# Two transformer layers: layer 1's first weight split and first projection moved into the end of layer 0

## The chip, the cores and the metric

The kernel runs on one core of one Trainium2 chip. The metric is the device time in microseconds (us) of one execution. The engines are named TensorE (PE in the profile), VectorE (DVE), ScalarE (ACT), GpSimd (POOL) and SyncE (SP); SyncE issues all transfers here.

## The reference

Eight sequences of 256 tokens with 512 features pass through two layers. Each layer is attention, an addition of its input, a layer norm, a feed-forward part, again an addition and a layer norm.

- Layer 0: attention with 32 query heads and 8 key/value heads of 16 features; feed-forward is one 512 x 512 product plus eight LoRA experts of rank 16, weighted by a sparsemax over router logits.
- Layer 1: attention with 32 query heads and 8 key/value heads of 128 features, rotary position encoding, causal mask; feed-forward 512 to 2048 to 512 with GELU.

```
q = (x @ wq).reshape(B, T, H, HD)      # layer 1: H = 32, HD = 128
k = (x @ wk).reshape(B, T, KV, HD)     # KV = 8
q = q * cos + _rotate_half(q) * sin
scores = einsum('bhtd,bhsd->bhts', q, k) / sqrt(HD)
att = softmax(where(mask, scores, -inf))
out = einsum('bhts,bhsd->bhtd', att, v) @ wo
```

## The kernel before, in words

**Split products.** All large products are done with two halves of each operand: a high half that is the value rounded to the matmul's format (ScalarE copies it, `ACT.Copy`) and a low half, the value minus the high half (VectorE or GpSimd subtracts it). `product` (line 22) makes three matmuls of it: high x high, high x low, low x high (lines 24 to 26). In the profile the three stand as L24, L25, L26.

**Stages.** `two_layers` calls `layer0`, `attention1` and `ffn1`, one after the other. Each opens its own block, with one program for each engine; between two blocks all engines meet in a barrier (L43 in the profile). Semaphores order the engines within a block. Data for layer 1 goes through DRAM: the output of layer 0 (`x2`), and its transpose in high and low halves (`x2T_hi`, `x2T_lo`).

**Layer 0** runs over eight batches (one sequence each). `batch(b, heads, tails)` has 16 steps, one for each pair of heads; in them the engines also do the projections of the next batch (`heads`) and the output projection, layer norms and feed-forward of the batch before (`tails`). The last batch (7) has no next one, so its steps hold less. Behind it comes `epilogue(7)`, the tail: turn (transpose) the attention's outputs, multiply by Wo (`attention_rows`), add and normalise on VectorE with a power on GpSimd (`rescale`), turn x1 (`turn_x1`), LoRA product (`lora_down`), base product (`base`), sparsemax on VectorE, `lora_up`, add and normalise, turn x2 (`turn_x2`), split it and store it. In this tail each engine mostly waits for another, since there is no other batch to work on. `epilogue` exists once for each engine, and the order in it is written out by hand.

**What is loaded early.** SyncE loads layer 1's first key and value weights and its rotary tables into `stage` and others during layer 0's first batch (`later`, semaphore `later_in`), and near the start of the last batch the transposed first sequence (into `early`) and the first query weights (into `rows`) (`last`, `last_in`).

**Layer 1's attention** runs over 8 groups of one key/value head and four query heads, and in each over 8 batches: 64 steps. A step n on TensorE is `scores(n - 1)`, `project(n)`, `turn(n - 1)`, `rows(n - 2)`, `values(n - 1)`. `project` is 24 matmuls of 256 columns for keys and values into PSUM bank 2 (`KVB`) and 48 for queries into banks 0 and 1 (`Q0`). ScalarE takes the values out (`projected`, L1432), VectorE rotates keys and queries out of the banks (L1532 to L1534), GpSimd adds the two parts (L1242, L1640), ScalarE makes the high half (L1436, L1440), GpSimd the low one (L1244, L1642). The very first query rotation's second half is added and split by VectorE. Before the loop of steps stands the start: ScalarE and VectorE and GpSimd split the weights of group 0 (L1390, L1236), then TensorE does `project(0, 0, 0)` with nothing else to do beside it, then waits for the transposed second sequence (`xt_in[1]`). SyncE's transfers at the start of this block are: wait until all of `x2T` is stored, then the transposed second sequence (high and low, 512 KB each), the output weights of group 0, the third sequence, the residual `Y` (4 MB), the other sequences, and the first feed-forward weights.

**PSUM and SBUF.** Each of the three stages has its own name for the whole PSUM (`l0_bank`, `a1_bank`, `f1_bank`). In layer 0 banks 0 and 1 hold scores, 2 and 3 the turned probabilities, 4 the weighted values, 5 to 7 the rest. `Qs` are two SBUF tiles of layer 0 of 2048 columns each, in which the rotated queries are stacked for their turn.

## Time and profile before

| | |
|---|---|
| median of 3 runs | 2257.12 us (2256.89 to 2257.73) |
| the profiled execution's own time | 2256.7 us |
| its span, first to last instruction | 2254.9 us |
| TensorE busy | 2152.6 us, 95% of the span |
| VectorE busy | 1516.2 us, 67% |
| ScalarE busy | 1094.7 us, 49% |
| GpSimd busy | 791.8 us, 35% |
| granted TensorE clock, mean | 0.981 of full speed |

The granted clock is 1.0 at 2.4 GHz and 0.5 at 1.2 GHz. A duration is that of one instruction (or of a merged group of them, marked x4 and the like). Matmuls overlap, so the distance between two starts tells more than a duration. The idle time in brackets is that of the engine just before the instruction, and the name behind the arrow is what ended it. The transposes are matmuls as well and stand in the profile with `ident` as one operand.

### The profile page before, as it was taken

What the parts mean: (1) busy time and instruction counts of PE and PEld (TensorE: products, weight loads), DVE (VectorE), ACT (ScalarE), POOL (GpSimd) and SP (SyncE); (2) the same over time, 40 slices, a digit from 0 to 9 for tenths busy, and PEclk for the clock granted to TensorE, in tenths of its full rate; (3) what the DMA queues carried; (4) which work ended last, traced back from release to release, by engine and by line L of the source; (5) the groups of instructions that cost most, each with busy time, mean ns of one, the idle gap of its engine ahead of it and who ended that gap; (6) DMA issues with size and microseconds to landing.
All of it is one profiled execution on the core that took longest, in us unless ns stands there. A gap on an engine that the chain in (4) does not pass through costs nothing. (4 is left out here: it accounts for less than half of the span.)

```text
span 2254.9 us, 45032 instructions
## 1 busy us (share of the span) xinstructions
PE 2152.6 (95%) x14656; PEld 1890.3 (84%) x14656; DVE 1516.2 (67%) x4834; ACT 1094.7 (49%) x2782; POOL 791.8 (35%) x620
## 2 busy tenths in 40 slices
PE   5799999987799999999999999999999998999998
PEld 4577777765799999999999999999999996888886
DVE  5466666664578777777777778777777896333336
ACT  4877787873344444444445434445344443222222
POOL 2444443422334433434434434335334334101011
PEclk7899999998899999999999999999999999999999
DMA  2110011121700100000000000000000000000001
GB/s 89 57 41 18 37 47 47 37 75 38 294 0 0 48 0 19 28 0 19 28 0 19 28 0 19 28 0 22 24 0 19 0 0 29 19 28 28 19 19 74
DMA packets 19832, 73.05 MB, mean 32 GB/s; under 512 B 2624, under 2 KB 3136, under 8 KB 17600
## 3 DMA queue, kind: packets, MB, share of 16 engines
q1 hardware_dynamic: 19776, 72.36, 9.0%
q8 instruction: 28, 0.46, 0.1%
q14 instruction: 28, 0.23, 0.0%
HBM read 55.57 MB, written 16.78 MB: 32 GB/s over the span
## 5 line engine op out<-in xcount | busy, mean ns | idle before, releaser
L1440 ACT ACTIVATE a_q_hi<-kept_rows 128x512 fp32r<-128x512 f32 x128 | 81.2, 634 | 403.0 <-POOL kept_rows L1242 400.9
L1427 ACT ACTIVATE kept_rows<-kept_rows,a_nmax 128x128 f32<-128x128 f32 (+1 forms) x512 | 226.9, 445 | 66.1 <-DVE a_nmax L1514 64.7
L26 PE MATMUL a_bank<-a_XT_hi,a_Wq_lo 128*128 (+1 forms) x896 | 253.6, 283 | 0.0
L24 PE MATMUL a_bank<-a_XT_hi,a_Wq_hi 128*128 (+1 forms) x896 | 253.6, 283 | 0.0
L25 PE MATMUL a_bank<-a_XT_lo,a_Wq_hi 128*128 (+1 forms) x896 | 253.6, 283 | 0.0
L825 DVE CUSTOM_DVE_ANT_0 l_p<-l_bank,kept_mask 128x256 f32<-128x256 f32 (+1 forms) x512 | 152.0, 353 | 141.0 <-issue 86.6
L1242 POOL TENSOR_TENSOR kept_rows<-kept_rows,a_tmp 128x512 f32<-128x512 f32 x127 | 164.3, 1294 | 191.5 <-DVE a_tmp L1534 191.5
L24 PE MATMUL a_bank<-a_Wo_hi,a_o_hi 128*128 128x512 f32 x512 | 205.5, 401 | 1.1 <-DVE a_o_lo L1492 1.1
L1640 POOL TENSOR_TENSOR a_k<-a_k,a_tmp 128x256 f32<-128x256 f32 x64 | 47.1, 737 | 453.4 <-DVE a_tmp L1534 453.4
L26 PE MATMUL a_bank<-a_Wo_hi,a_o_lo 128*128 128x512 f32 x512 | 199.8, 390 | 0.0
L25 PE MATMUL a_bank<-a_Wo_lo,a_o_hi 128*128 128x512 f32 x512 | 199.4, 390 | 0.0
L1244 POOL TENSOR_TENSOR a_q_lo<-kept_rows,a_q_hi 128x512 fp32r<-128x512 f32 x127 | 164.3, 1294 | 94.6 <-ACT a_q_hi L1440 94.6
L618 ACT ACTIVATE l_p<-l_p,l_nmax 128x256 f32<-128x256 f32 (+1 forms) x512 | 190.5, 449 | 11.8 <-DVE l_nmax L825 11.0
L1525 DVE TENSOR_SCALAR kept_rows<-kept_rows,a_rinv 128x128 f32<-128x128 f32 (+1 forms) x512 | 169.5, 389 | 4.5
L26 PEld LDWEIGHTS a_bank<-a_XT_hi,a_Wq_lo 128*128 128x128 f32 x896 | 172.0, 192 | 0.0
L25 PEld LDWEIGHTS a_bank<-a_XT_lo,a_Wq_hi 128*128 128x128 f32 x896 | 172.0, 192 | 0.0
L24 PEld LDWEIGHTS a_bank<-a_XT_hi,a_Wq_hi 128*128 128x128 f32 x896 | 172.0, 192 | 0.0
L1928 DVE TENSOR_TENSOR f_h_lo<-f_h,f_h_hi 128x512 fp32r<-128x512 f32 x64 | 47.3, 779 | 175.4 <-ACT f_h_hi L1847 175.2
L1514 DVE CUSTOM_DVE_ANT_0 kept_rows<-a_bank,kept_mask 128x128 f32<-128x128 f32 (+1 forms) x512 | 151.1, 351 | 1.3 <-PE a_bank L26 1.3
L1492 DVE TENSOR_TENSOR a_o_lo<-a_bank,a_o_hi 128x512 fp32r<-128x512 f32 x128 | 88.2, 689 | 94.1 <-ACT a_o_hi L1415 83.0
L1555 DVE TENSOR_TENSOR a_pT_lo<-a_bank,a_pT_hi 128x512 fp32r<-128x512 f32 x192 | 120.6, 683 | 26.6 <-ACT a_pT_hi L1447 26.5
L1835 ACT ACTIVATE f_h<-f_bank,f_b 128x512 f32<-128x512 f32 x64 | 43.2, 685 | 159.4 <-PE f_bank L26 146.4
(268 smaller groups left out, 6589.9 us busy)
## 6 DMA issues: line engine op xcount, KB each, us to landing
kept_stage<-w_attn SPq DMA_DIRECT2D x7, 1536.0 KB, 6.1
kept_stage<-w_attn SPq DMA_DIRECT2D x8, 1024.0 KB, 4.9
kept_raw<-w_ffn SPq DMA_DIRECT2D x8, 513.0 KB, 3.5
kept_rows<-xT SPq DMA_DIRECT2D x8, 512.0 KB, 5.5
l_X<-x SPq DMA_DIRECT2D x8, 512.0 KB, 3.9
x<-l_X SPq DMA_DIRECT2D x16, 256.0 KB, 2.0
x2T_hi<-kept_stage SPq DMA_DIRECT2D x8, 512.0 KB, 4.3
x2T_lo<-kept_stage SPq DMA_DIRECT2D x8, 512.0 KB, 5.1
```

The lines of the kernel that those rows point to most:

```text
L24: pe.matmul(out, w[0], x[0], start=first, stop=False)
L25: pe.matmul(out, w[0], x[1], start=False, stop=False)
L26: return pe.matmul(out, w[1], x[0], start=False, stop=last)
L618: act.activation(t, t, ACT.Exp, bias=nmax[:, st, j:j + 1], scale=-1.0).then_inc(exp_done, 1)
L825: dve.tensor_tensor_reduce(t, src, msk, -SCALE, BIG, ALU.add, ALU.min, nmax[:, st, j:j + 1]).then_inc(masked, 1)
L1242: eng.tensor_tensor(q32[:, hs, :], q32[:, hs, :], tmp[:, hs, :], ALU.add).then_inc(q_rot, 1)
L1244: eng.tensor_tensor(q[1][:, hs, :], q32[:, hs, :], q[0][:, hs, :].bitcast(F32), ALU.subtract).then_inc(q_lo, 1)
L1427: act.activation(t, t, ACT.Exp, bias=nmax[:, j:j + 1], scale=-1.0, accum_out=rsum[:, j:j + 1]).then_inc(exp_done, 1)
L1492: dve.tensor_tensor(dst, bank[:, Q0 + i, :].rearrange("p (h s) -> p h s", h=2), o[0][:, 2 * i:2 * i + 2, :].bitcast(F32), ALU.subtract).th ...
L1514: dve.tensor_tensor_reduce(t, src, msk, -SCALE, BIG, ALU.add, ALU.min, nmax[:, j:j + 1]).then_inc(masked, 1)
L1525: dve.tensor_scalar(t, t, rinv[:, half * HG + h:half * HG + h + 1], None, ALU.mult).then_inc(p_ready, 1)
L1555: dve.tensor_tensor(pT[1][:, c], bank[:, S0 + i, :], pT[0][:, c].bitcast(F32), ALU.subtract).then_inc(pT_lo, 1)
```

## The change

The weight tiles of layer 1's group (`Wk1`, `Wv1`, `Wq1`, high and low) and one PSUM tensor `bank` are now made in `two_layers` and handed to the stages. Layer 0's two `Qs` tiles become views of the two halves of `Wq1`.

In layer 0's last batch, ScalarE copies the high halves of Wk and Wv behind step 4, and those of Wq in two pieces behind steps 7 and 10; GpSimd subtracts the low halves in its steps 5 (keys and values), 11 and 12 (queries). In the tail TensorE does the projection of layer 1's first step in six pieces of 12 matmuls: keys between the two turns of the outputs, values behind the second one, the first query head behind the attention rows, the second between the two turns of x1, the third and the fourth behind `lora_up`. It waits for the low halves, for the early loads, and for banks 2 and 0 to be read for the last time.

In layer 1 the splits of group 0 and `project(0, 0, 0)` are gone, and the semaphores' counts are one lower. SyncE no longer waits for the low half of group 0's keys and values before it loads the output weights.

```diff
@@ layer0
-        Qs = tuple(sb(f"Qs{t}", [P, H, 2, 2, HD], F32R) for t in range(TT))
+        Qs = tuple(Wq1[t][:].rearrange("p k (h a c d) -> p (k h) a c d", a=2, c=2, d=HD) for t in range(TT))
@@ layer0, TensorE
+            def project_next(w, c, out):
+                for kt in range(KT):
+                    product(pe, out, halves(w, slice(None), kt, tok(c)), (early[:, 0, kt], early[:, 1, kt]), kt == 0, kt == KT - 1)
             def epilogue(m):
                 turn_outputs(m, 0)
+                wait(pe, last_in, 16 * len(last))
+                wait(pe, kv1_lo, 1)
+                wait(pe, pT_done, NP * B)
+                project_next(Wk1, 0, bank[:, 2, 0:S])
                 turn_outputs(m, 1)
+                project_next(Wv1, 0, bank[:, 2, S:])
                 attention_rows(m, 0, 0)
                 attention_rows(m, 0, 1)
                 attention_rows(m, 1, 0)
                 attention_rows(m, 1, 1)
+                wait(pe, masked, 4 * NP * B)
+                wait(pe, q1_lo, 2)
+                project_next(Wq1, 0, bank[:, 0, 0:S])
                 turn_x1(m, 0)
+                project_next(Wq1, 1, bank[:, 0, S:])
                 turn_x1(m, 1)
                 lora_down(m)
...
                 lora_up(m, 1)
+                project_next(Wq1, 2, bank[:, 1, 0:S])
+                project_next(Wq1, 3, bank[:, 1, S:])
                 turn_x2(m, 0)
                 turn_x2(m, 1)
@@ layer0, ScalarE
+            def split_next_keys():
+                wait(act, later_in, 16 * len(later))
+                for i, w in enumerate((Wk1, Wv1)):
+                    ins = act.activation(w[0][:].rearrange("p k c -> p (k c)"), later[0][0][:, i * KT * P:(i + 1) * KT * P], ACT.Copy)
+                ins.then_inc(kv1_hi, 1)
+            def split_next_queries(i):
+                wait(act, last_in, 16 * len(last))
+                wait(act, q_turned, 8 * B)
+                act.activation(Wq1[0][:, 2 * i:2 * i + 2], last[2][0].rearrange("p (k c) -> p k c", k=KT)[:, 2 * i:2 * i + 2],
+                               ACT.Copy).then_inc(q1_hi, 1)
...
+                    if i == 4 and not heads:
+                        split_next_keys()
+                    if i in (7, 10) and not heads:
+                        split_next_queries((7, 10).index(i))
@@ layer0, GpSimd
...
+                    if i == 5 and not heads:
+                        split_next_keys()
+                    if i in (11, 12) and not heads:
+                        split_next_queries(i - 11)
@@ attention1, SyncE
                 if b == 1:
-                    sp.wait_ge(wkv_lo, 1)
                     sp.dma_start(raw[:, 0:QO], wa[:, 0, KV + QO:]).then_inc(raw_in, 16)
@@ attention1, TensorE
-            project(0, 0, 0)
             pe.wait_ge(xt_in[1], 32)
             step(1, 1, 0, 0)
@@ attention1, ScalarE
-            split_qkv(0, first=True)
             projected(0), keys(0), queries(0, 0), queries(0, 1)
@@ attention1, VectorE
-            dve.wait_ge(w_hi, 1)
-            for part in kv_parts:
-                ins = low_half(dve, part, 0)
-            ins.then_inc(wkv_lo, 1)
-            split_wq(0)
             keys(0), queries(0, 0), queries(0, 1)
```

## Rows read from the trace of the kernel before

**Rows 1.** The page's 40 slices: TensorE's busy share in tenths.

```profile
PE   5799999987799999999999999999999998999998
```

**Rows 2.** Timeline, start of layer 1: start, duration, instruction, [idle before, releaser].

```profile
567.83 0.63 ACT L1390 ACTIVATE a_Wk_hi<-kept_stage 128x512 fp32r<-128x512 f32 x1 [2.10 <-PEq L43]
...
570.36 0.58 PE L24 MATMUL a_bank<-kept_early,a_Wk_hi 128*128 128x256 f32 x1 [5.27 <-DVE a_Wv_lo L1236]
...
571.23 0.43 SPq L1251 DMA_DIRECT2D a_XT_lo<-x2T_lo  x1
...
575.13 0.38 ACT L1432 ACTIVATE a_vT<-a_bank 128x256 f32<-128x256 f32 x1 [4.26 <-PE a_bank L26]
...
577.98 0.69 DVE L1532 TENSOR_TENSOR kept_rows<-a_bank,kept_cos 128x512 f32<-128x512 f32 x1 [1.13 <-PE a_bank L26]
...
583.46 0.69 DVE L1242 TENSOR_TENSOR kept_rows<-kept_rows,a_tmp 128x512 f32<-128x512 f32 x1 [0.55 <-POOL a_q_lo L1244]
...
585.69 2.05 PE L1311 MATMUL a_bank<-a_k,kept_rows 128*128 128x128 f32 x8 [4.69 <-DVE a_q_lo L1244]
```

**Rows 3.** Timeline of TensorE in the tail of layer 0, same columns.

```profile
531.90 0.63 PE L348 MATMUL l_bank<-kept_ident,l_Oat 128*128 128x128 f32 x4 [1.50 <-DVE l_OT_lo L870]
...
533.94 0.80 PE L24 MATMUL l_bank<-l_Wo_hi,l_OT_hi 128*128 128x512 f32 x1 [1.41 <-DVE l_OT_lo L870]
...
540.02 0.39 PE L26 MATMUL l_bank<-l_Wo_hi,l_OT_lo 128*128 128x512 f32 x1
...
542.11 0.40 PE L26 MATMUL l_bank<-l_Wo_hi,l_OT_lo 128*128 128x512 f32 x1
...
544.88 0.66 PE L373 MATMUL l_bank<-kept_ident,l_X 128*128 128x128 f32 x4 [2.37 <-DVE l_X L863]
...
545.87 0.66 PE L373 MATMUL l_bank<-kept_ident,l_X 128*128 128x128 f32 x4 [0.33 <-DVE l_X L863]
...
547.70 4.00 PE L382 MATMUL l_bank<-l_Lr,l_x1T 128*128 128x136 f32 x16 [1.18 <-ACT l_x1T L636]
...
551.34 0.79 PE L24 MATMUL l_bank<-l_Wb_hi,l_x1T_hi 128*128 128x512 f32 x1
...
556.65 0.38 PE L401 MATMUL l_bank<-kept_ident,l_hw 128*128 128x128 f32 x2
...
562.99 0.66 PE L416 MATMUL l_bank<-kept_ident,l_X 128*128 128x128 f32 x4 [3.16 <-DVE l_X L863]
...
563.98 1.11 PE L416 MATMUL l_bank<-kept_ident,l_X 128*128 128x128 f32 x4 [0.33 <-DVE l_X L863]
```

**Rows 4.** Stretches: length; busy time (instructions) per engine; granted clock; DMA share, GB/s.

```profile
533.00:534.00 1.00, 0.06 (x1) 0.06 (x1) 0.69 (x1) 0.17 (x1) 0.00 (x0) 0.55 0.99 406
...
546.00:547.00 1.00, 0.53 (x4) 0.29 (x4) 0.00 (x0) 1.00 (x3) 1.00 (x1) 0.87 0.00 0
```

**Rows 5.** Timeline, last batch of layer 0, and one subtraction of layer 1.

```profile
498.79 1.49 ACT L618 ACTIVATE l_p<-l_p,l_nmax 128x256 f32<-128x256 f32 x4 [0.70 <-DVE l_nmax L825]
...
503.88 1.27 POOL L1075 TENSOR_TENSOR l_x1T_lo<-l_x1T,l_x1T_hi 128x512 fp32r<-128x512 f32 x1 [3.21 <-ACT l_x1T_hi L636]
...
524.29 0.55 POOL L1068 TENSOR_TENSOR l_rstd<-l_veps,l_mhalf 128x1 f32<-128x1 f32 x1 [11.15 <-DVE l_veps L858]
...
570.96 2.72 POOL L1236 TENSOR_TENSOR a_Wq_lo<-kept_rows,a_Wq_hi 128x1024 fp32r<-128x1024 f32 x1 [3.04 <-ACT a_Wq_hi L1390]
```

**Rows 6.** Tile of the first batch's input: duration min/median/max, first and last start.

```profile
L24 PE MATMUL a_bank<-kept_early,a_Wq_hi x16: 277/280/285, 574.9 to 580.3; 128*128 128x256 f32 x16
```

**Rows 7.** Timeline of TensorE in the last batch, at 2.4 GHz.

```profile
505.40 2.12 PE L382 MATMUL l_bank<-l_Lr,l_x1T 128*128 128x136 f32 x16
...
507.47 0.64 PE L325 MATMUL l_bank<-l_pT,l_V 128*32 128x256 f32 x8
```

**Rows 8.** DMA issues: count, KB, us from issue to landing.

```profile
a_XT_lo<-x2T_lo SPq DMA_DIRECT2D x1, 512.0 KB, 4.5
...
kept_Y<-x SPq DMA_DIRECT2D x1, 4096.0 KB, 18.6
```

More of the change, by code:

```diff
@@ L33, in layer0 @@
 def layer0(nc, xT_in, x_in_t, w_qkv, w_o, w_base, w_lr, w_lb, b_base_row, b_router_row, cos_t, sin_t, mask_t, ident_t,
-           inv_k, x2, x2T_hi, x2T_lo, stage, mask, ident, later, early, rows, last, x2T_stored):
+           inv_k, x2, x2T_hi, x2T_lo, stage, mask, ident, later, early, rows, last, x2T_stored, Wk1, Wv1, Wq1, bank):
     H, G, HD, E, R = 32, 8, 16, 8, 16
@@ L1093, in split_late, with split_next_keys, split_next_queries @@
                 pool.tensor_tensor(dst, src, hi.bitcast(F32), ALU.subtract).then_inc(w_lo, 1)
+            def split_next_keys():
+                wait(pool, kv1_hi, 1)
+                for i, w in enumerate((Wk1, Wv1)):
+                    ins = pool.tensor_tensor(w[1][:].rearrange("p k c -> p (k c)"), later[0][0][:, i * KT * P:(i + 1) * KT * P],
+                                             w[0][:].rearrange("p k c -> p (k c)").bitcast(F32), ALU.subtract)
+                ins.then_inc(kv1_lo, 1)
+            def split_next_queries(i):
+                wait(pool, q1_hi, i + 1)
+                pool.tensor_tensor(Wq1[1][:, 2 * i:2 * i + 2], last[2][0].rearrange("p (k c) -> p k c", k=KT)[:, 2 * i:2 * i + 2],
+                                   Wq1[0][:, 2 * i:2 * i + 2].bitcast(F32), ALU.subtract).then_inc(q1_lo, 1)
             def batch(b, heads, tails):
@@ L1229, in staged @@
         def staged(part, g):
-            if part in q_parts_of and isinstance(g, int) and g == 0:
-                return rows_t[:, part[2] - KV:part[3] - KV]
             return raw[:, part[2]:part[3]]
@@ L1271, in project @@
             def project(n, b, g):
-                pe.wait_ge(wkv_lo, g + 1)
+                if not isinstance(g, int):
+                    pe.wait_ge(wkv_lo, g)
                 def xT(kt):
@@ L1286, in project @@
                 mm.then_inc(kv_done, 1)
-                pe.wait_ge(wq0_lo, g + 1)
-                pe.wait_ge(wq1_lo, g + 1)
+                if not isinstance(g, int):
+                    pe.wait_ge(wq0_lo, g)
+                    pe.wait_ge(wq1_lo, g)
                 for h in range(HG):
@@ L1390, in high_half, with split_qkv @@
                 return act.activation(flat(0, part), staged(part, g), ACT.Copy)
-            def split_qkv(g, first=False):
-                if not first:
-                    act.wait_ge(kv_done, B * g)
-                    act.wait_ge(raw_in, 32 * g)
+            def split_qkv(g):
+                act.wait_ge(kv_done, B * g - 1)
+                act.wait_ge(raw_in, 32 * g)
                 for part in kv_parts:
@@ L1398, in split_qkv @@
                 ins.then_inc(w_hi, 1)
-                if not first:
-                    act.wait_ge(q_done, 2 * B * g)
+                act.wait_ge(q_done, 2 * B * g - 2)
                 for part in q_parts_of:
@@ L1646, in split_qkv @@
             def split_qkv(g):
-                if not isinstance(g, int) or g > 0:
-                    pool.wait_ge(w_hi, 4 * g + 1)
-                    for part in kv_parts:
-                        ins = low_half(pool, part, g)
-                    ins.then_inc(wkv_lo, 1)
-                pool.wait_ge(w_hi, 4 * g + 3)
+                pool.wait_ge(w_hi, 4 * g - 2)
+                for part in kv_parts:
+                    ins = low_half(pool, part, g)
+                ins.then_inc(wkv_lo, 1)
+                pool.wait_ge(w_hi, 4 * g)
                 low_half(pool, q_parts_of[1], g).then_inc(wq1_lo, 1)
             def split_wo(g):
-                pool.wait_ge(w_hi, 4 * g + 4)
+                pool.wait_ge(w_hi, 4 * g + 1)
                 low_half(pool, o_part, g).then_inc(wo_lo, 1)
             def group(g):
-                split_qkv(g)
+                if not isinstance(g, int):
+                    split_qkv(g)
                 step(g * B)
@@ L1685, in _, with ffn1 @@
             rescale(B - 3)
-def ffn1(nc, w_ffn, ident, raw1, b2, out, Y):
+def ffn1(nc, w_ffn, ident, raw1, b2, out, Y, bank):
     G, FT, C = 8, 2, 4
@@ L2020, in two_layers @@
         early = sb("early", [P, 2, KT, S], F32R)
+        bank = ctx.enter_context(nc.psum_tensor("bank", [P, 8, D], F32))
+        Wk1, Wv1, Wq1 = (tuple(sb(f"{name}_{half}", [P, KT, n], F32R) for half in ("hi", "lo")) for name, n in (("Wk1", P), ("Wv1", P), ("Wq1", D)))
         rows = sb("rows", [P, KT * S + 3 * D])
@@ L2029, in two_layers @@
                ins["b_router"], ins["cos0"], ins["sin0"], ins["mask"], ins["ident"], ins["inv_k"], x2, x2T_hi, x2T_lo,
-               stage, mask, ident, later, early, rows, last, x2T_stored)
+               stage, mask, ident, later, early, rows, last, x2T_stored, Wk1, Wv1, Wq1, bank)
         Y, raw1, b2 = sb("Y", [P, NT, D]), sb("raw1", [P, 2 * KT * P + 2]), sb("b2", [P, D])
         attention1(nc, x2.rearrange("p b t d -> p (b t) d"), x2T_hi, x2T_lo, ins["w_attn1"], ins["w_ffn1"], ins["b2"],
-                   cos1, sin1, mask, ident, stage, early, rows, raw1, b2, Y, x2T_stored)
-        ffn1(nc, ins["w_ffn1"], ident, raw1, b2, out.rearrange("b (t p) d -> p (b t) d", p=P), Y)
+                   cos1, sin1, mask, ident, stage, early, rows, raw1, b2, Y, x2T_stored, Wk1, Wv1, Wq1, bank)
+        ffn1(nc, ins["w_ffn1"], ident, raw1, b2, out.rearrange("b (t p) d -> p (b t) d", p=P), Y, bank)
 def kernel(**inputs):
```

26 lines of the change are left out of this document (12 added, 14 removed).

## The prediction

> **What bounds the kernel now.** I began with the page. Its row of TensorE in 40 slices stands at 9 tenths nearly everywhere after the start and dips to 7 in the tenth and eleventh slice [rows 1]; at 56.4 us a slice that is 507 to 620 us, the end of layer 0 and the start of layer 1's attention. Elsewhere the change touches nothing, and there the engine has no gap to give. So the question is what orders these 50 us, and I went to the timeline of that stretch, engine by engine.
>
> The start of layer 1's attention is a chain with nothing beside it [rows 2]. The barrier between the two layers ends at 567.8. ScalarE copies the first high halves, VectorE and GpSimd subtract the low ones, and TensorE starts only at 570.36, after 5.27 us of idleness that the low half of Wv ends. It projects 24 keys-and-values matmuls, and at 575.13 ScalarE can take the values out. VectorE rotates the keys, then stands still 1.13 us until the first query bank is projected (577.98). From there rotation, GpSimd's sum, ScalarE's high half and the low half follow each other, and at 585.69, after 4.69 us of idleness, TensorE begins the scores.
>
> The tail of layer 0 is a second chain, TensorE in turn with the others [rows 3]: it waits 1.50 us before the second turn of outputs, 1.41 before the attention rows, 2.37 and 0.33 before the two turns of x1, 3.16 before the first turn of x2. In this tail the granted clock falls twice: from 2.4 to 1.2 GHz in the microsecond at 533 and again in that at 546 [rows 4], each time after a stretch in which the engine had mostly waited.
>
> **The change part by part.**
>
> *Splits in the last batch.* ScalarE gets two 512-wide copies at step 4 and one 1024-wide copy each at steps 7 and 10. A 512-wide one takes 0.63 [rows 2], a 1024-wide one by that at most 1.3. At step 7 ScalarE already idles 0.70 on VectorE [rows 5], so the copy makes it late by at most 0.6, ahead of transposes for which TensorE, behind its own queue, is late anyway. I count 0 (bounds 0 and 1 for all three places: each could cost its own overhang once). GpSimd gets two subtractions of 512 and two of 1024 columns. Of 1024 columns one takes 2.72 [rows 5], so the first pair takes about 2.7 and the second 5.4. The first pair lies in an idle stretch of 3.21 before the low half of x1, the second in one of 11.15 before a rescale [rows 5]. Cost 0; without cover it would be 8.1. The loads they wait for are issued before the last batch's first steps, and SP issues nothing more for it, so its queue isn't moved. The queries' halves take over the two tiles of stacked queries, free once the last batch's turns are done, long before. No transfer moves in time except as layer 1 moves; SP loses one wait in layer 1 (on the low half of Wk and Wv) that was over before it reached it.
>
> *The projection's pieces in the tail.* There are 72 matmuls of 256 columns, in six pieces of 12. In the profile 16 of one line, each third in turn, start between 574.9 and 580.3 [rows 6]: 5.4 / 45 = 0.12 each at 2.4 GHz, so 1.4 per piece, and twice that less a little at 1.2 GHz (2.56). I take the pieces in order.
> - Keys, before the second turn of outputs: the gap is 1.50. Fits at 2.4 GHz, which is granted until 533.5. Cost 0; at 1.2 GHz 1.1.
> - Values, before the attention rows: gap 1.41. Cost 0; at 1.2 GHz 1.2.
> - First queries, before the first turn of x1: gap 2.37, cost 0.
> - Second queries stand between the two turns of x1, where the gap is 0.33 and the second tile of X is already normalised. This one costs: 1.4 - 0.33, less the little that the turn leaves, 0.9. Behind it wait the second turn of x1, ScalarE's two copies, and with them the LoRA product, so 0.9 goes on the path; at 1.2 GHz 2.1.
> - Third and fourth, before the turns of x2: 2.8 in a gap of 3.16, cost 0; at 1.2 GHz 5.1 - 3.16 = 1.9.
>
> *What the clock gives back.* The two gaps ahead of the attention rows are now filled, so the fall at 533 should not come. Of the 24 starts of the attention rows the first 14 steps (533.94 to 540.02) take 6.08, the last 9 (to 542.11) 2.09, that is 0.232 each [rows 3]. All at 0.232 makes 14 x 0.232 = 3.25: 2.8 saved. The second fall, at 546, followed an idle stretch of 2.37 and two short turns. With two pieces of queries there, the longest pauses left are 2.37 - 1.4 = 1.0 us and the 1.18 before the LoRA product [rows 3], and I take it that the clock holds. Then the LoRA product, from 547.70 to 551.34 = 3.64, takes what it takes in the last batch at 2.4 GHz, 505.40 to 507.47 = 2.07 [rows 3, 7]: 1.6 saved. The 18 base matmuls from 551.34 to 556.65 = 5.31 take 18 x 0.232 = 4.2: 1.1 saved. The sparse routing on VectorE, beside them, is no longer than they are. The second turn of x2 ran at 1.2 GHz for 1.11, against 0.66 for the first: 0.4 saved, and it is on the way to the barrier. Bounds of the whole clock term: 0 if it falls where it did, 5.9 as summed.
>
> Tail: 0.9 - 2.8 - 1.6 - 1.1 - 0.4 = -5.0.
>
> *The start of layer 1.* Without splits and projection, ScalarE takes the values out at 567.83 instead of 575.13. From there to the first queries' rotation it was 2.85, of which 1.13 was the wait for TensorE [rows 2]: now 1.72, so 569.55. From 577.98 to TensorE's scores it was 7.71, and I keep that whole: the second queries' rotation waited for TensorE as well, but it was over 0.55 before VectorE had GpSimd's low half to go on (583.46), so it wasn't on the path. Scores start at 569.55 + 7.71 = 577.26 against 585.69: 8.4 saved. Is the path then really free? TensorE waits for the second batch's transposed input before anything else. Its low half is issued at 571.23 and lands 4.5 later, at 575.7 [rows 2, 8]: 1.5 before it is needed. This issue hangs on the last stores of layer 0 and moves with the barrier, so the margin stays. The residual (4 MB) is issued within 2 us behind it and lands 18.6 after its issue [rows 8], near 592, and VectorE asks for it only at the end of the first step, some 18 us after the scores start: again enough. What is late next is thus the same rotation chain, now on its own. Bounds for this part: 8.4, less up to 2 if the landing is late; and since TensorE now stands idle some 12 us before the scores, its first microseconds there run at 1.2 GHz as now, with plus or minus 0.7 by where the clock rises.
>
> Sum: -5.0 - 8.4 = -13.4. The profiled execution took 2256.7 with a span of 2254.9, so 2243.3 by it. The median of the three runs shown is 2257.12, 0.4 above it: 2243.7.
>
> **The rivals.**
>
> *The clock falls again after the turns of x1.* For it: the stretch from the end of the first queries' piece to the LoRA product still holds two pauses and eight transposes. Against: the two falls in the tail came after more waiting than that. The LoRA product and the first base matmuls then keep their present times: 1.6 + 1.1 = 2.7 less saved, -10.7, 2246.4.
> The Trainium skill's page "TensorE: Matmul & The Clock Gate", in the section on the PE-mode transpose, says that transposes don't count as activity for the clock in the way other matmuls do. By that rule this rival is the likely case, and the time would be this one. The rows here don't decide it: the fall at 546 came after 2.37 us of idleness and after transposes, and either could be its cause.
>
> *The clock falls at 533 all the same.* Then the whole clock term is gone and the tail costs 0.9: -7.5, 2249.6. For it: the pieces are short, and before them TensorE waits on the last outputs of the batch. Against: the fall came after some 2.9 us of waiting, which are just what is filled.
>
> *A transfer takes the place.* If the second batch's input lands 3 us later than now, TensorE starts 1.5 late: 2245.2; inside the forecast's own range, it would show as idleness that a DMA ends.
>
> *Slower than before: the pieces run at 1.2 GHz throughout.* If the tail never leaves 1.2 GHz, the delays are 1.1 + 1.2 + 2.1 + 1.9 = 6.3, and what runs at 2.4 GHz now doubles: 9 steps of the attention rows and about 25 later ones of 512 columns, 34 x 0.20 = 6.8. Together 13.1 against the 8.4 of the start: +4.7, 2261.8. It decides as soon as these delays exceed 8.4. Against it: the clock stands at 2.4 GHz when the tail begins, and each piece makes the engine busier than now.
>
> *It doesn't do what it says.* A copy or a subtraction in the last batch isn't covered, and the batch ends later by up to 9: then -4 or so, 2253, near no change. GpSimd's gaps are larger than the work, so I give it little.
>
> **How the numbers follow.** Forecast as summed 0.52, within 2242 to 2245.5; clock falling after x1 0.22; clock falling at 533 0.12; late transfer 0.04; uncovered splits 0.06; slower 0.04. The likeliest is 2243.7. The range from 2241.5 to 2250 takes in both clock cases and leaves out about 0.15. What a measurement of this kernel can tell from no change is about 0.2%, 4.5 us. Below 2252.6 lie all cases but the last two, and a small part of the uncovered splits: 0.91. Within 0.2%: the rest of these, 0.05. Slower: 0.04.
>
> **What would show it.** Right: ScalarE's first operation after the barrier takes the values out of the bank; TensorE's scores follow the barrier by 9.4 us instead of 17.9; its granted clock is 1.0 from 530 to the LoRA product; the two turns of x1 are about 1.9 apart instead of 1.0; the barrier is 5 us earlier. Wrong: 1.2 GHz in the attention rows, idleness before the scores that a DMA ends, a last batch that is longer than now, or a third of the gain lost again in the first steps of layer 1. If the time is over 2252, one of the covers or the start chain is misread; under 2241, something else moves that I have not seen.

## The result, and the profile after

The changed kernel takes 2236.45 us (median of six runs, 2234.20 to 2238.47), the kernel before, beside it, 2257.52 (2256.89 to 2259.29): a ratio of 0.9905, interval 0.9892 to 0.9917. That is 21.1 us less, where 13.4 were forecast; 2236.45 lies 5.0 under the lower end of the forecast's range. The profiled execution took 2234.42 with a span of 2232.6, against 2256.7 and 2254.9 before: 22.3 less.

In the tail of layer 0 nearly everything came as forecast. The timeline of the changed kernel (start, duration, instruction, [idle before, releaser]), against [rows 3]:

```profile
529.92 0.66 PE L348 MATMUL bank<-kept_ident,l_Oat 128*128 128x128 f32 x4 [0.63 <-DVE l_Oat L869]
...
532.08 0.63 PE L348 MATMUL bank<-kept_ident,l_Oat 128*128 128x128 f32 x4
...
534.12 0.50 PE L24 MATMUL bank<-l_Wo_hi,l_OT_hi 128*128 128x512 f32 x1
...
539.59 0.39 PE L26 MATMUL bank<-l_Wo_hi,l_OT_lo 128*128 128x512 f32 x1
...
542.36 0.66 PE L373 MATMUL bank<-kept_ident,l_X 128*128 128x128 f32 x4 [0.94 <-DVE l_X L897]
...
544.28 0.60 PE L373 MATMUL bank<-kept_ident,l_X 128*128 128x128 f32 x4
546.05 2.12 PE L382 MATMUL bank<-l_Lr,l_x1T 128*128 128x136 f32 x16 [1.18 <-ACT l_x1T L652]
547.92 0.48 PE L24 MATMUL bank<-l_Wb_hi,l_x1T_hi 128*128 128x512 f32 x1
...
552.20 0.38 PE L401 MATMUL bank<-kept_ident,l_hw 128*128 128x128 f32 x2
```

The idle times of 1.50 and 1.41 are gone, the attention rows end at 539.59 instead of 542.11, the two turns of x1 are 1.92 apart instead of 0.99, the LoRA product takes 2.12 instead of 4.00. In the two microseconds of [rows 4] the granted clock is now 1.00 (one engine's stretches: length, busy time, granted clock, DMA share, GB/s):

```profile
533.00:534.00 1.00, 1.00 (x10) 1.00 1.02 418
546.00:547.00 1.00, 0.94 (x8) 1.00 0.00 0
```

The start of layer 1, against [rows 2]:

```profile
562.91 0.38 ACT L1476 ACTIVATE a_vT<-bank 128x256 f32<-128x256 f32 x1 [2.10 <-PEq L43]
...
566.30 0.43 SPq L1298 DMA_DIRECT2D a_XT_lo<-x2T_lo  x1
...
570.83 0.69 PE L1349 MATMUL bank<-kept_ident,a_vT 128*128 128x128 f32 x2 [10.65 <-DMA a_XT_lo<-x2T_lo]
...
572.35 2.04 PE L1357 MATMUL bank<-a_k,kept_rows 128*128 128x128 f32 x8 [0.83 <-DVE a_q_lo L1291]
```

ScalarE's first operation behind the barrier takes the values out. The second batch's input lands at 570.8, 1.5 ahead of the scores, and TensorE turns the values behind it; the scores come 9.44 behind the barrier (9.4 forecast).

What was not forecast comes later. VectorE's low half of V, once per step of layer 1, in the kernel before and in the changed one (count, durations in ns, first and last start):

```profile
L1502 DVE TENSOR_TENSOR a_V_lo<-a_bank,a_V_hi x64: 404/425/425, 587.8 to 1856.3; 128x256 fp32r<-128x256 f32 x64
```

```profile
L1545 DVE TENSOR_TENSOR a_V_lo<-bank,a_V_hi x64: 406/424/426, 574.4 to 1832.0; 128x256 fp32r<-128x256 f32 x64
```

At the first step the kernel is 13.4 us ahead (587.8 against 574.4), which is the forecast's whole sum. From the first to the last of the 64 steps it was 1268.5 and is 1257.6: 10.9 more are won, in steps whose instructions are the same as before. From the last one to the end it was 398.6 and is 400.6: 2.0 are lost. 13.4 + 10.9 - 2.0 = 22.3, the difference of the spans.

The 10.9 are in the projections' matmuls. The page's largest group of them, before and after (busy us, mean ns of one):

```profile
L26 PE MATMUL a_bank<-a_XT_hi,a_Wq_lo 128*128 (+1 forms) x896 | 253.6, 283 | 0.0
```

```profile
L26 PE MATMUL bank<-a_XT_hi,kept_Wq_lo 128*128 (+1 forms) x896 | 250.3, 279 | 0.0
```

A duration is no pitch (the distance from one start to the next). The pitch stands in the timeline of one projection of 72 matmuls, first, second, and last, before and after:

```profile
1232.91 0.28 PE L24 MATMUL a_bank<-a_XT_hi,a_Wk_hi 128*128 128x256 f32 x1
1233.03 0.28 PE L25 MATMUL a_bank<-a_XT_lo,a_Wk_hi 128*128 128x256 f32 x1
...
1241.43 0.28 PE L26 MATMUL a_bank<-a_XT_hi,a_Wq_lo 128*128 128x256 f32 x1
```

```profile
1213.13 0.28 PE L24 MATMUL bank<-a_XT_hi,kept_Wk_hi 128*128 128x256 f32 x1
1213.25 0.28 PE L25 MATMUL bank<-a_XT_lo,kept_Wk_hi 128*128 128x256 f32 x1
...
1221.42 0.28 PE L26 MATMUL bank<-a_XT_hi,kept_Wq_lo 128*128 128x256 f32 x1
```

8.52 / 71 = 0.1200 us before, 8.29 / 71 = 0.1168 after, at the same granted clock, for the same instructions. 56 of the 64 projections read XT, the tile with the transposed sequences but the first, which lies in `early`: 4032 x 3.2 ns = 12.9 us; the intervals themselves sum up to 477.5 us before and 464.1 after, 13.4 less. Against it, the matmuls of groups 1 to 7 that read the early tile became slower (a mean pitch of 118.4 ns before, 119.9 after; 0.7 us in all), and at the seven starts of a group TensorE waits 1.6 us more for the low half of the weights. What else differs is where the tiles lie: the change makes Wk, Wv and Wq (24,576 bytes of each partition) ahead of the kept rows instead of inside layer 1, and XT moves up by as much.

### The profile page after: what moved, and what is told of

It reads as the page before. It is cut to its first block and busy times, and to the rows that moved or that the text cites. A ratio compares the mean times of both kernels' runs of the same rounds, so it can differ in the third digit from the quotient of the medians.

```text
span 2232.6 us, 44997 instructions
## 1 busy us (share of the span) xinstructions
PE 2133.5 (96%) x14656; PEld 1872.2 (84%) x14656; DVE 1513.9 (68%) x4831; ACT 1094.5 (49%) x2782; POOL 796.4 (36%) x623
## 5 line engine op out<-in xcount | busy, mean ns | idle before, releaser
L1470 ACT ACTIVATE kept_rows<-kept_rows,a_nmax 128x128 f32<-128x128 f32 (+1 forms) x512 | 227.0, 444 | 64.5 <-DVE a_nmax L1557 63.6
L26 PE MATMUL bank<-a_XT_hi,kept_Wq_lo 128*128 (+1 forms) x896 | 250.3, 279 | 0.0
L25 PE MATMUL bank<-a_XT_lo,kept_Wq_hi 128*128 (+1 forms) x896 | 250.1, 279 | 0.0
L24 PE MATMUL bank<-a_XT_hi,kept_Wq_hi 128*128 (+1 forms) x896 | 250.1, 279 | 0.0
L859 DVE CUSTOM_DVE_ANT_0 l_p<-bank,kept_mask 128x256 f32<-128x256 f32 (+1 forms) x512 | 152.1, 353 | 140.9 <-issue 86.3
L24 PE MATMUL bank<-a_Wo_hi,a_o_hi 128*128 128x512 f32 x512 | 205.6, 402 | 1.1 <-DVE a_o_lo L1535 1.1
L26 PE MATMUL bank<-a_Wo_hi,a_o_lo 128*128 128x512 f32 x512 | 200.1, 391 | 0.0
L25 PE MATMUL bank<-a_Wo_lo,a_o_hi 128*128 128x512 f32 x512 | 199.3, 389 | 0.0
L26 PEld LDWEIGHTS bank<-a_XT_hi,kept_Wq_lo 128*128 128x128 f32 x896 | 168.4, 188 | 0.0
L24 PEld LDWEIGHTS bank<-a_XT_hi,kept_Wq_hi 128*128 128x128 f32 x896 | 168.4, 188 | 0.0
L25 PEld LDWEIGHTS bank<-a_XT_lo,kept_Wq_hi 128*128 128x128 f32 x896 | 168.4, 188 | 0.0
```

The costliest lines, as they stand in the source:

```text
L24: pe.matmul(out, w[0], x[0], start=first, stop=False)
L25: pe.matmul(out, w[0], x[1], start=False, stop=False)
L26: return pe.matmul(out, w[1], x[0], start=False, stop=last)
L859: dve.tensor_tensor_reduce(t, src, msk, -SCALE, BIG, ALU.add, ALU.min, nmax[:, st, j:j + 1]).then_inc(masked, 1)
L1470: act.activation(t, t, ACT.Exp, bias=nmax[:, j:j + 1], scale=-1.0, accum_out=rsum[:, j:j + 1]).then_inc(exp_done, 1)
```

## The experiments

Sixteen runs follow, one of them of the changed kernel again, in four groups of four; those of a group share a chip. A run's layer 0 varies by itself: in the traces of both64, all64, keys64, probs64, outs64 and ffn64, which are the same up to there, the first turn of outputs starts between 528.2 and 533.9 us. So a stretch is read from a mark within it, and a whole time only to some 3 us.

### Placement alone

```
-        Qs = tuple(sb(f"Qs{t}", ...) for t in range(TT))
+        Qs = tuple(Wq1[t][:].rearrange(...) for t in range(TT))
...
-        Wk, Wv = pair("Wk", ...), pair("Wv", ...)
-        Wq, Wo = pair("Wq", ...), pair("Wo", ...)
+        Wo = pair("Wo", ...)
...  in two_layers, between early and rows:
+        Wk1, Wv1, Wq1 = (tuple(sb(...)) ...)
```

> The kernel before, with one edit: layer 1's key, value and query weights (24,576 bytes a partition) get their place ahead of the kept rows instead of inside layer 1, as in the changed kernel, and layer 0's query scratch lies in the place of the query weights. Every instruction and every wait stays. Theory 'placement' (TensorE reads weights and moving rows at a pace that hangs on where the two tiles lie to one another): the weight loads of XT against Wq go from 192 to 188 ns and the matmuls from 283 to 279 ns, a step of layer 1 from 20.05 to about 19.8 us, 2257.5 becomes 2247 to 2250. Rival 'order' (the 10 us that layer 1 gained came with the first projection's move, by another phase between TensorE and the other engines, or by waits at a group's start): 192 and 283 ns stay, and the time stays within 0.1% of 2257.5.

Measured: 2249.31 us (2249.08 to 2249.47), ratio 0.996 (0.9947 to 0.9974), 8.7 less than the kernel before it ran beside. Its steps:

```profile
L1501 DVE TENSOR_TENSOR a_V_lo<-a_bank,a_V_hi x64: 406/425/426, 588.0 to 1846.6; 128x256 fp32r<-128x256 f32 x64
```

and, of its page, the row of XT's matmuls:

```profile
L26 PE MATMUL a_bank<-a_XT_hi,kept_Wq_lo 128*128 (+1 forms) x896 | 250.3, 279 | 0.0
```

1258.6 from first to last step, 9.9 less than before, with no instruction or wait changed: the intervals between XT's matmuls sum up to 464.3 us instead of 477.5, and 3.3 come back elsewhere. The rival "order" falls. What is left to the change itself is 2249.3 to 2236.5, 12.9 us, where 13.4 were summed; the two times are from different chips.

### 32 bytes on both sides, or on one

Pads are unused columns, `sb("pad_a", [P, n])` ahead of the key weights and `sb("pad_b", [P, n])` behind the query weights; nothing else changes.

> The changed kernel with 32 unused bytes ahead of the key weights and 32 behind the query weights. The weights now lie at the same offset modulo 64 bytes as XT and at another than the early tile, as in the kernel before; each tile is still in the region where the changed kernel has it. Theory 'placement modulo 64 bytes': XT against Wq is slow again (192 and 283 ns), early against Wq fast (188 and 279 to 281), the time 2236.5 + 8 = about 2244 to 2247, which is the forecast's 2243.7 and a little. Rival 'region' (what counts is how far apart the tiles lie, or in which part of the memory): nothing moves, 188 and 279 ns, 2236.5. Rival 'order': 2236.5 too.

> The changed kernel with 32 unused bytes ahead of the key weights alone. By 'placement modulo 64 bytes' the weights then differ by 32 from both the early tile and XT: both pairs at 188 and 279 ns. The early pair has 504 matmuls in groups 1 to 7 at some 2 ns a pitch, so about 1 us less: 2235 to 2236. By 'region': 192 and 283 ns stay for the early pair, 2236.5.

Measured: with both pads 2228.81 us (2227.54 to 2229.05), ratio 0.987 (0.9855 to 0.9885): neither of the two expectations. XT's matmuls became faster still, a pitch of 113.3 ns. With the front pad alone 2234.48 (2234.05 to 2235.30), ratio 0.9894 (0.9879 to 0.9909): XT at 116.7 ns as in the changed kernel, the early tile's at 118.3 instead of 119.9, as expected. The theory "modulo 64" falls, which wanted XT slow with both pads, and the rival "region" too: with pads of 32 and 32 each tile lies in the same region as without.

### The distance of XT to its weights, modulo 128

Modulo 128 means the rest that is left when the distance in bytes is divided by 128.

```
+        sb("pad_b", [P, 24])      # pad_b96: 96 bytes behind the query weights
+        sb("pad_b", [P, 8])       # pad_b32: 32 bytes
+        sb("pad", [P, 16])        # before_pad64: in the kernel before, between XT and Wk
```

> The changed kernel with 96 unused bytes behind the query weights: these stay where they are, everything behind them lies 96 bytes further, and XT's distance to the weights it is multiplied with, 65,568 bytes in the changed kernel, becomes 65,664, a multiple of 128 (in the kernel before it was 57,344 to 114,688, all multiples of 128; in the version with 32 bytes on both sides 65,600, 64 over one). Theory 'distance modulo 128': XT's matmuls go back to 283 ns and its weight loads to 192, layer 1's steps to the pace of the kernel before: +9 to +10 us in layer 1 against the changed kernel, 2244 to 2247 in all, which is the forecast and a little. Rival 'far apart is enough': 279 ns or less stays, and 2228 to 2237.

> The changed kernel with 32 unused bytes behind the query weights: XT's distance to them becomes 65,600, 64 over a multiple of 128, as in the version with 32 bytes on both sides; the early tile's stays 0 modulo 128. Theory 'distance modulo 128': XT's matmuls at 275 to 276 ns, the early tile's at 283 (192 for the load); steps of layer 1 as fast as in the version with both pads but for the 504 early matmuls (about 1 us more): 2230 to 2231 if the last part follows too, 2232 to 2233 if the 2.0 us of the last part don't. Rival 'absolute place': as the version with 32 bytes ahead of the weights alone, where everything behind lies at the same addresses: 279 ns and 2234.5.

> The kernel before with one edit: 64 unused bytes between layer 1's XT and the key weights, so that XT's distance to its weights is 64 over a multiple of 128 instead of on it; XT stays where it was, right ahead of the weights, the order of the work too. Theory 'distance modulo 128': XT's matmuls go from 283 to 275 or 276 ns, the 8 steps of a group take 158.9 us instead of 160.8, layer 1 about 13 us less: 2243 to 2246, with nothing of the change in it. Rival 'the weights must lie far from XT' (in the changed kernel they lie below it with three tiles between): 283 ns and 2257 stay, or 281 as in the version with 96 bytes: 2254.

Measured: pad_b96 2241.86 us (2240.40 to 2242.85), ratio 0.9927 (0.9914 to 0.9941), XT's pitch 118.6 ns, not quite the 120.0 of before; pad_b32 2231.83 (2230.14 to 2233.11), ratio 0.9887 (0.9872 to 0.9902), 113.3 ns. The sharpest is before_pad64: 64 unused bytes in the old kernel make it 2245.88 (2244.02 to 2249.30), ratio 0.995 (0.9936 to 0.9964), with 113.6 ns, as expected; the weights needn't lie far. Together (the pitch is the mean of a projection's 71 intervals, median of the 56 projections):

| version | XT less Wq, bytes | modulo 128 | pitch, ns |
|---|---|---|---|
| before | -65,536 | 0 | 120.0 |
| pad_b96 | 65,664 | 0 | 118.6 |
| changed; before_place; after_pad32 | 65,568 | 32 | 116.7 |
| after_unplace; pad_b32 | 65,600 | 64 | 113.3 |
| before_pad64 | -65,600 | 64 | 113.6 |

The address of one tile alone doesn't order these rows. The changed kernel, pad_b32 and pad_b96 have the weights in one place and 116.7, 113.3 and 118.6 ns; after_pad32 and pad_b32 have XT and all behind it in one place and 116.7 and 113.3. The early tile, with the same weights, shows the same order in groups 1 to 7 (mean pitch): 119.9 ns at a distance of 0 modulo 128 (changed kernel), 118.4 at 32 (before), 118.6 at 96 (before_pad64) and 115.3 at 64 (both64, below).

### The changed kernel again, and both tiles 64 away

```
+        sb("pad_a", [P, 16]) ... weights ... sb("pad_b", [P, 8])
...  in epilogue:
                 turn_x1(m, 0)
-                project_next(Wq1, 1, bank[:, 0, S:])
                 turn_x1(m, 1)
+                project_next(Wq1, 1, bank[:, 0, S:])
```

> The changed kernel itself once more, timed on the same chip as the three others of this call: its six earlier runs spread from 2234.2 to 2238.5 us, more than the differences that are to be read. Expected 2235 to 2237; all placement theories agree on it.

> The changed kernel with 64 unused bytes ahead of the key weights, 32 behind the query weights, and the second query piece behind the second turn of x1. Both the early tile and XT are then 64 over a multiple of 128 away from the weights. Theory 'distance modulo 128': XT's matmuls at 275 to 276 ns (as with pads of 32 and 32: 2228.8), the early tile's at 276 instead of 281 (504 of them, some 1 us less), and 0.9 us from the moved piece: 2226.5 to 2228. Rival 'absolute places': the time lies between 2229 and 2237, as the versions before.

Measured on one chip: the changed kernel 2235.17 us (2234.69 to 2236.11), ratio 0.99 (0.9884 to 0.9916); both64 2227.43 (2226.00 to 2228.55), ratio 0.9863 (0.9847 to 0.9879). It beats both kernels, by 30.9 and 7.7. Its projection:

```profile
1211.74 0.28 PE L24 MATMUL bank<-a_XT_hi,kept_Wk_hi 128*128 128x256 f32 x1
1211.85 0.28 PE L25 MATMUL bank<-a_XT_lo,kept_Wk_hi 128*128 128x256 f32 x1
...
1219.78 0.28 PE L26 MATMUL bank<-a_XT_hi,kept_Wq_lo 128*128 128x256 f32 x1
```

8.04 / 71 = 0.1132. Its steps:

```profile
L1545 DVE TENSOR_TENSOR a_V_lo<-bank,a_V_hi x64: 408/425/426, 575.2 to 1828.2; 128x256 fp32r<-128x256 f32 x64
```

Summed over layer 1, the intervals between XT's matmuls make 451.0 us, 26.5 less than before. But first to last step takes 1253.0, only 15.4 less. The rest came back, mostly as waits. TensorE's weight loads between 640 and 1800 us, in the kernel before and in both64 (busy, mean ns | idle before, releaser):

```profile
L1323 PEld LDWEIGHTS a_bank<-kept_ident,kept_rows 128*128 128x128 f32 x228 | 31.9, 140 | 0.1
L24 PEld LDWEIGHTS a_bank<-kept_early,a_Wk_hi 128*128 128x128 f32 x28 | 5.2, 187 | 3.0 <-POOL a_Wv_lo L1236 3.0
```

```profile
L1369 PEld LDWEIGHTS bank<-kept_ident,kept_rows 128*128 128x128 f32 x236 | 33.0, 140 | 8.1 <-DVE kept_rows L1568 1.5
L24 PEld LDWEIGHTS bank<-kept_early,kept_Wk_hi 128*128 128x128 f32 x28 | 5.3, 189 | 5.4 <-POOL kept_Wv_lo L1283 5.4
```

The probabilities, which VectorE scales, are now late for their transposes: the loads for these stand idle 8.1 us instead of 0.1. The row puts only 1.5 of the 8.1 down to VectorE, but in 49 of the 52 first transposes found in this stretch, the transpose starts 54 to 56 ns behind the end of VectorE's scaling, where in the kernel before it mostly came 0.43 us behind. In intervals between matmuls it is 4.9 us at the step from XT's projection to the transposes, 1.2 at the same step in the first batches, 3.3 among the transposes. GpSimd's subtraction at a group's start adds 2.4, the values' turn at the probabilities 1.6. That is 13.4; less 2.3 that other kinds of matmuls gain, 11.1 = 26.5 - 15.4.

### Every pair 64 away, and one pair at a time

> The version before this one, with more pads: the keys 64 away from the queries modulo 128, the values from the transposed probabilities, the attention outputs from the output weights, and in the last part XT from W1 and h from W2. In the versions so far all these pairs lie at multiples of 128 or 32 beside. Theory 'distance modulo 128' holds for every pair of a stationary and a moving tile: keys against queries from 283 to 276 ns, values against probabilities too (1,536 matmuls of 256 columns or so, at 3 ns: some 3 to 4 us less), the products of 512 columns from 390 ns to a little less: 2220 to 2225. Rival 'it is the pair of XT and its weights alone' (or: it shows only where weight loads follow one another at 256 columns for long): 2226.5 to 2228, as the version before.

Measured: 2241.25 us (2239.64 to 2243.09), ratio 0.9926 (0.9912 to 0.9940), 13.8 slower than both64 and outside both expectations. The values' matmuls of 256 columns did go to 113 ns, but XT's went to 117.8, with XT and weights at the very addresses of both64, and W1's of 512 columns from 227.0 to 233.3. So four more, each aimed at one pair, from both64. A second pad of 64 behind the moved tile brings what lies behind it to 128 bytes further, 0 modulo 128 again; outs64 has no second pad.

```
+        sb("pad_k", ...)  k32, k = ...  sb("pad_k2", ...)      # keys64
+        sb("pad_p", ...)  pT = ...  sb("pad_o", ...)           # probs64
+        sb("pad_o", ...)  o = ...                              # outs64
+        sb("pad_w", ...)  W1, W2, b1 = ...  sb("pad_w2", ...)  # ffn64
```

> The fastest version so far (pads of 64 and 32 around the weights, the second query piece moved; XT's matmuls follow one another every 113.3 ns, 2227.4 us) with the keys alone moved 64 bytes away from the queries, everything behind them back at 0 modulo 128. The version with all pads fell back to 117.8 ns for XT, although XT and its weights lay at the same addresses. If the pair of keys and queries is what broke XT's rhythm: 117.8 ns here and some 2237 to 2239. If not: 113.3 ns stay, keys against queries go from 119 or 120 to 118, 2226 to 2228.

> The fastest version so far with the transposed probabilities alone moved 64 bytes away from the values. In the version with all pads the values' matmuls of 256 columns went from 120 to 113 ns. Expected for them the same here; if this pair is what broke XT's rhythm, 117.8 ns for XT and 2237 to 2239, otherwise 113.3 and 2226 to 2228 (128 x 3 matmuls by 6 ns is 2 us at most, and TensorE waits for VectorE by now).

> The fastest version so far with the attention outputs alone moved 64 bytes away from the output weights. These products have 512 columns; in the version with all pads their pitches changed from 227, 231 and 236 ns to 226, 229 and 232 with the mean up by 0.9. They stand ahead of nothing that XT's projection needs, so if XT's rhythm hangs on what TensorE reads just before it, this or the keys should break it: 117.8 ns and 2237 to 2239; otherwise 113.3 and 2227 to 2229.

> The fastest version so far with W1 and W2 alone moved 64 bytes away from the last part's XT (the tiles of layer 1 all stay). In the version with all pads these 768 matmuls of 512 columns went from 227.0 to 233.3 ns. If that is what the distance does at 512 columns: 768 x 6.3 ns = 4.8 us more in the last part at most, XT of layer 1 unchanged at 113.3: 2231 to 2232. If it was something else in the version with all pads: 2227 to 2228.

Measured, in this order: 2240.58 us (2239.75 to 2242.21), 2236.89 (2232.58 to 2240.34), 2235.58 (2233.32 to 2239.26), 2231.97 (2230.62 to 2235.52). By their times only ffn64 lies where it was expected; probs64 and outs64 lie 7 to 11 us above what was expected for a version that keeps XT's pitch, though both keep it, and the values' matmuls of 256 columns in probs64, expected at 113 ns, have a mean of 118. keys64 shows what broke the rhythm:

```profile
1215.69 0.28 PE L24 MATMUL bank<-a_XT_hi,kept_Wk_hi 128*128 128x256 f32 x1
1215.81 0.28 PE L25 MATMUL bank<-a_XT_lo,kept_Wk_hi 128*128 128x256 f32 x1
...
1224.06 0.28 PE L26 MATMUL bank<-a_XT_hi,kept_Wq_lo 128*128 128x256 f32 x1
```

8.37 / 71 = 0.1179. The keys moved by 64 bytes, the values, probabilities and outputs behind them by 128; the 0.1132 of XT and its weights are gone in all projections. The other three keep XT at 113.3. In outs64 the output products (with Wo, 512 columns) went from a mean pitch of 228.4 to 233.2 ns. But they went to 232.5 in probs64 and to 232.4 in keys64 as well, where the outputs' distance to Wo is as before modulo 128. In ffn64 those of W1 went to 233.3, and from the last step to the end it takes 403.4 instead of 398.6, the 4.8 expected. So the distance of a pair isn't all. For XT, 64 is the best distance at 256 columns; for W1 at 512 columns it is worse than 0. And the place of tiles outside the pair counts: of the output products by the two runs above, and of XT by keys64, where it decides in which of two steady rhythms the projection runs. That it is the keys and not the 128 bytes behind them is likely, since all64 moves the keys by 64 too, but wasn't run alone. Why, these runs don't tell. The whole times of these four spread by up to 7.8 us within one version; by the traces, first to last step takes 1265.8 in keys64, 1259.8 in probs64, 1260.9 in outs64 and 1252.7 in ffn64, against 1253.0 in both64. The slower output products are some 6 us of probs64's 6.8 and most of outs64's 7.9 (about 1,500 matmuls by 4 to 5 ns).

### The schedule's own terms

```
 epilogue of pieces_last: ... lora_up(m, 1), turn_x2(m, 0), turn_x2(m, 1), then all six pieces
 epilogue of kv_behind:   ... attention_rows(m, 1, 1), keys, values, first queries, turn_x1(m, 0) ...
 epilogue of q1_behind:   ... turn_x1(m, 0), turn_x1(m, 1), second queries, lora_down(m) ...
```

> The changed kernel with all six pieces of the first projection behind the last turn of x2 instead of between the turns and products of the tail; the splits stay where they are. Theory 'pieces hold the clock' (the forecast's): the tail up to the last turn is as long as in the kernel before, so +5.0 us against the changed kernel; then the 72 matmuls come uncovered but for the 3.9 us in which the last adds and stores run anyway: 72 x 0.12 = 8.6 us at 2.4 GHz, up to 18 at 1.2, so +5 to +14 more. 2246 to 2256 in all. Rival 'the tail's gain isn't the clock's': the tail up to the last turn stays at the changed kernel's length, and the time is 2241 to 2245.

Measured: 2245.35 us (2244.59 to 2246.96), ratio 0.9942 (0.9927 to 0.9957), 8.9 over the changed kernel and just under the expected 2246 to 2256. Its tail falls back to the kernel before:

```profile
534.86 0.80 PE L24 MATMUL bank<-l_Wo_hi,l_OT_hi 128*128 128x512 f32 x1 [1.41 <-DVE l_OT_lo L904]
...
548.48 3.99 PE L382 MATMUL bank<-l_Lr,l_x1T 128*128 128x136 f32 x16 [1.17 <-ACT l_x1T L652]
...
565.44 0.56 PE L24 MATMUL bank<-kept_early,kept_Wk_hi 128*128 128x256 f32 x1
565.80 0.41 PE L25 MATMUL bank<-kept_early,kept_Wk_hi 128*128 128x256 f32 x1
```

The LoRA product is at 3.99 again. The pieces begin at 1.2 GHz (a pitch of 0.21) and reach 2.4 after eleven of them. From the first turn of outputs to the barrier it takes 45.0 us against 33.0 in the changed kernel.

> The changed kernel with the key and value pieces behind the last attention rows, directly ahead of the first query piece, instead of behind the first and the second turn of the outputs. Theory 'pieces hold the clock' (the forecast's 2.8 us for the attention rows): the clock falls near 533 as in the kernel before, the rows take 8.1 us instead of 5.7, then 24 + 12 matmuls (4.3 us) stand ahead of x1's first turn, which comes at about 546.4 instead of 542.4: +4.0, 2240.5. Rival 'the clock would have held without them': only the two pieces' 2.85 us less the 0.94 that TensorE waits there now: +1.9 less 0.2, 2238.

Measured: 2237.88 us (2236.47 to 2240.97), ratio 0.9911 (0.9898 to 0.9925). The whole time doesn't decide between 4.0 and 1.7; the trace does:

```profile
531.47 0.66 PE L348 MATMUL bank<-kept_ident,l_Oat 128*128 128x128 f32 x4 [0.63 <-DVE l_Oat L869]
...
535.67 0.79 PE L24 MATMUL bank<-l_Wo_hi,l_OT_hi 128*128 128x512 f32 x1 [1.41 <-DVE l_OT_lo L904]
...
548.34 0.60 PE L373 MATMUL bank<-kept_ident,l_X 128*128 128x128 f32 x4
```

and of its stretches, in the columns of those above:

```profile
536.00:538.00 2.00, 2.00 (x6) 0.50 0.22 84
```

From the first turn of outputs to that of x1 it takes 16.87 us; in the changed kernel 542.36 - 529.92 = 12.44. That is +4.4, and the clock stands at 0.50 in the attention rows. The keys' and values' pieces hold it up.

> The changed kernel with the second query piece behind the second turn of x1 instead of between the two turns. The forecast puts 0.9 us on the piece between: the second turn then follows 1.0 us behind the first instead of 1.9, and the piece lies in the 1.18 us in which TensorE waits for x1's copy anyway, but for 0.2 to 0.3. Expected 0.6 to 0.9 us less: 2235.6 to 2235.9. Rival 'the clock needs the piece there': TensorE would fall to 1.2 GHz in the LoRA product (4.0 instead of 2.1 us), +2 to +3: 2238.5 to 2239.5.

Measured: 2233.17 us (2233.05 to 2235.53), ratio 0.9894 (0.9879 to 0.9909). In the trace the second turn of x1 follows 0.99 behind the first, and from the first turn of outputs to the LoRA product it takes 545.40 - 530.06 = 15.34 against 16.13: 0.8 less, with the clock at 1.00 in the product. The 0.9 of the forecast is confirmed within 0.1. The median is lower by 3.3, and 1.8 of that stand at the other end: from the last step of layer 1 to the end it takes 398.8 us against 400.6 (see below).

## Why the prediction was wrong

Its own sum came out. Splits in the last batch: 0 forecast; the first turn of outputs starts 0.2 later (529.92 against 529.74), less than runs differ by, so that a term below some 3 us here could not be told from 0. Tail: -5.0 forecast; from the first turn of outputs to the barrier it takes 33.0 us instead of 38.1. Start of layer 1: -8.4 forecast; from the barrier to the scores it takes 9.4 us instead of 17.9. That the first step is ahead by just 13.4 has some luck in it, as the start of the tail fell within 0.2. The experiments bear two terms out: second queries between the turns 0.8 for 0.9, and keys and values moved behind the attention rows 4.4 for the 4.0 expected. The two rivals on the clock in the tail fell: 1.00 is granted at 533 and at 546.

By the rule of the Trainium skill's page "TensorE: Matmul & The Clock Gate", section on the PE-mode transpose, the clock should have fallen behind the turns of x1; the row says 1.00, and the measurement decides. It doesn't refute the rule by itself, since the pieces of the projection lie on both sides of the first turn; but in q1_behind, where the two turns follow one another, it is 1.00 in the LoRA product too.

The step that failed is the sentence in the first part, "Elsewhere the change touches nothing, and there the engine has no gap to give". The change moves weights in memory, and with them the pitch of 4032 matmuls: -9.9 us in layer 1's steps (before_place), which the sum didn't contain in any term or bound. The forecast's 2243.7 less these 9.9 and plus the 2.0 lost in the last part is 2235.8, against 2236.45 measured. That there was no gap to give was read from TensorE's busy share, and a busy engine can be busy at another pace. The change's diff showed the new allocation, and the early tile's row stood at 277 to 285 ns [rows 6] beside XT's at 283; I read one of the two and took it for all.

Two smaller things were missing. In the last part 2.0 us are lost to the clock. Stretches of TensorE where layer 1 passes into it, before and after (length, busy, granted clock, DMA share, GB/s):

```profile
1878.00:1880.00 2.00, 0.82 (x4) 1.00 0.24 27
1880.00:1882.00 2.00, 2.00 (x10) 1.00 0.67 238
1882.00:1884.00 2.00, 2.00 (x18) 1.00 0.35 49
```

```profile
1854.00:1856.00 2.00, 1.03 (x4) 0.99 0.33 49
1856.00:1858.00 2.00, 2.00 (x6) 0.50 0.60 222
1858.00:1860.00 2.00, 2.00 (x10) 0.66 0.07 12
```

In the kernel before the engine waits there too and keeps 2.4 GHz; in the changed one it falls to 1.2 for some 3 us. before_place and before_pad64 lose the same 2.0 (400.7 and 400.6 from the last step to the end), both64 and after_unplace don't (398.6 and 398.7). But neither the placement nor the moved projection alone decides it: q1_behind has the tiles where the changed kernel has them, waits the same 1.05 and 2.16 us in this place and keeps 2.4 GHz (398.8):

```profile
1856.00:1858.00 2.00, 2.00 (x10) 1.00 0.88 254
```

What does decide it these runs don't show. And 1.0 of the 10.9 isn't in before_place, which takes 1258.6 from first to last step; versions placed like the changed kernel lie between 1257.5 and 1258.8 themselves, so this is no more than runs differ by.

The arithmetic closes to half a microsecond: 12.9 us for the change without its placement (13.4 forecast), 8.7 for the placement, 21.6 against 21.1 measured.

## What to carry to other kernels

When a diff moves or adds a tile, every pair of operands with one in front of it and one behind it has a new distance, and the pitch of long runs of matmuls must be read from both kernels' timelines before a gain is put down to the schedule. As a control run the old kernel with the new placement alone, and try a few pads of 32 or 64 bytes on their own merit: here one of 64 in the old kernel gave 12.5 us. Such a pad has to be tried in the whole kernel, since what helps one pair can slow another, and since the engines beside TensorE take back what they can't follow.

## What the runs showed of the hardware

- Matmuls of 128 x 256 on 128 x 128 weights in fp32r follow one another every 113.3, 113.6, 116.7, 117.8, 118.6 or 120.0 ns at 2.4 GHz in XT's projections, by where the tiles lie; within 0.1 ns this is the same in at least 53 of a run's 56 projections.
- The Trainium skill's page "TensorE: Matmul & The Clock Gate", section on the back-to-back issue gap, gives 262 cycles for 256 columns as the isolated gap between two matmuls, an estimate of 109.2 ns at 2.4 GHz, and the same page (what happens when a matmul is issued) describes two independent read ports for the two operands. No placement here reached 109.2 in the projections. Whatever the ports do, the pace of this kernel depends on how the two tiles lie to one another, by 6.7 ns between best and worst; these runs don't show whether the reads are what meets.
- The pattern is periodic: in the changed kernel the starts go 113, 116, 117, 120 ns again and again, with 64 bytes 113, 113, 114. When a projection of before_pad64 begins, it has 121, 121, 116 and 114 before it settles. In keys64 another steady pattern stands, of 117 to 119 ns, with XT and its weights at the same addresses.
- A distance of 64 bytes modulo 128 instead of 0 is worth 6.4 ns in XT's projections of 256 columns (120.0 to 113.6 in before_pad64) and costs 6.3 in W1's products of 512 columns (227.0 to 233.3 in all64 and ffn64).
- The pitch of a pair also changes when only other tiles move: 113.3 to 117.8 ns for XT (keys64), 228.4 to 232.5 ns for the output products (probs64, keys64).
- After the same two pauses of 1.05 and 2.16 us TensorE's granted clock fell to 0.50 in the changed kernel and stayed at 1.00 in q1_behind.
